# Reordering the run-up of the first attention stage of an eight-core, four-layer kernel

### What is the reference?

```python
x = x + _L0_xattn_ref(_layernorm(x), ctx_2048, Wq, Wk, Wv)      # x: 16 x 100 x 256, ctx: 16 x 1444 x 256
...
q = x @ Wq.T                                                    # 32 heads of 8
k_raw = context @ Wk.T
v_raw = context @ Wv.T
kv = jnp.concatenate([k_raw, v_raw], axis=-1).reshape(b, m, 32, 8, 2)
k, v = kv[..., 0], kv[..., 1]                                   # then heads before tokens
q, k = _rmsnorm(q), _rmsnorm(k)
attn = softmax(einsum('bhnd,bhmd->bhnm', q, k) * 8 ** -0.5)
out = einsum('bhnm,bhmd->bhnd', attn, v)
```

### Which lines change?

- The context of batch 0 is loaded as its first four tiles and then the rest, and the weights `Wkv` ahead of both; the expert weights go ahead of the small router weights.
- The values' tile loses its padding (9 columns for a head instead of 32), so it needs no clears but the column of ones; `qbd` is cleared one batch at a time, the second behind tile 1. VectorE clears two banks of PSUM instead.
- Only batch 0's queries are made ready ahead of the tiles. Batch 1's are normalised and split at steps 1 and 5, turned at step 8, and placed by GpSimd after tile 10.
- The scale is found in two phases, for weights and batch 0 after step 3, for batch 1 after step 7; batch 1's sum of squares is taken in four quarters.
- 8 tiles instead of 6 are projected in float32. The order in which pieces of the context are split changes, and each lowered part is made in two halves.
- 16 warm-up matmuls instead of 2 at the start, which wait for the float32 identity only; fewer later.

```diff
-WARM_START = 2
+WARM_START = 16
...
-        gpsimd.memset(vs[:, VS // 2:], 0.0).then_inc(cleared, 1)
-        gpsimd.memset(self.qbd[:].bitcast(F32), 0.0).then_inc(cleared, 1)
-        pool.wait_ge(cleared, 3)
         gpsimd.memset(vs[:, :, :, HD0:HD0 + 1], 1.0).then_inc(cleared, 1)
+        self.clear(0)
+    def clear(self, b):
+        self.k.nc.gpsimd.memset(self.qbd[:, b].bitcast(F32), 0.0).then_inc(self.cleared, 1)
...
-        vector.memset(self.vs[:, 0:VS // 2], 0.0).then_inc(self.cleared, 1)
+        for bank in self.sums_banks:
+            vector.memset(self.k.psum[:, bank, 0:4 * S], 0.0).then_inc(self.flushed, 1)
...
     def pe(self, pe):
-        pe.wait_ge(self.ident_ready, 2)
+        pe.wait_ge(self.ident_ready, 1)
...
 PIECE = 4
-SPLITS = [(0, 1), (0, 2), (1, 0), (1, 1), (1, 2), (0, 0)]
-SPLIT_STEPS = [3, 4, 6, 9, 12, 15]
+SPLITS = [(0, 2), (1, 0), (1, 1), (1, 2), (0, 0), (0, 1)]
+QUARTERS = 4
+SUMS_STEP = 3
+SCALE_STEP = (3, 7)
+TURN_STEP = 8
+PLACES_STEP = 10
+WEIGHTS_STEP = 5
+HIGH_STEPS = [6, 9, 11, 13, 15, 17]
+LOW_STEPS = [[7, 7], [10, 11], [12, 13], [14, 15], [16, 17], [18, 19]]
...
+        self.k.nc.gpsimd.tensor_scalar(self.Wkv_parts[:, 0], self.Wkv[:], self.ups[:, 1:2], None, ALU.mult).then_inc(self.wh_ready, 1)
...
+        pool.wait_ge(self.scales_ready, b + 1)
...
-    def low(self, dve, n):
+    def low(self, dve, n, w):
-        src, hi, lo = self.piece(b, p)
+        src, hi, lo = (a[:, w] for a in self.piece(b, p))
...
-    def pe_turn(self, pe):
+    def pe_turn(self, pe, b):
         k = self.k
-        for b in range(B):
-            pe.wait_ge(self.qs_ready, b + 1)
-            flat = self.qs[:, b].rearrange("p h s d -> p (h s d)")
-            for g in range(G0):
-                last = k.nc.tensor.transpose(self.psum16[:, b, g * P:g * P + S], flat[:, g * P:(g + 1) * P], k.ident16[0:S, 0:S])
-            last.then_inc(self.qt_done, 1)
+        pe.wait_ge(self.qs_ready, b + 1)
+        flat = self.qs[:, b].rearrange("p h s d -> p (h s d)")
+        to = k.psum[:, self.QT[b], :].bitcast(F16)
+        for g in range(G0):
+            for rows in stripes(P):
+                last = k.nc.tensor.transpose(to[rows, g * P:g * P + S], flat[:, g * P + rows.start:g * P + rows.stop], k.ident16[0:S, 0:S])
+        last.then_inc(self.qt_done, 1)
...
+        act.wait_ge(self.cleared, 2)
+        act.wait_ge(self.qt_done, 1)
+        for h in range(DVE_SPREADS, 4):
+            rows = slice(32 * h, 32 * h + 32)
+            last = self.k.nc.scalar.activation(self.place(0, h), self.turned(0)[rows], ACT.Copy)
+        last.then_inc(self.qbd_ready, 1)
...
+    def dve_turned(self, dve):
+        dve.wait_ge(self.qt_done, 2)
+        self.k.nc.vector.tensor_copy(self.turned1[:], self.turned(1)).then_inc(self.turned_ready, 1)
+    def pool_places(self, pool):
+        pool.wait_ge(self.turned_ready, 1)
+        for h in range(4):
+            self.k.nc.gpsimd.tensor_copy(self.place(1, h), self.turned1[32 * h:32 * h + 32]).then_inc(self.placed, 1)
+            pool.wait_ge(self.placed, h + 1)
+        pool.sem_inc(self.qbd_ready, 1)
...
-        pool.wait_ge(cleared, 4)
+        pool.wait_ge(cleared, 2)
         for n in range(NT):
             squares(n)
             values(n)
-            if n == 2:
+            if n == 1:
+                start.clear(1)
+                pool.wait_ge(cleared, 3)
+            if n == WEIGHTS_STEP:
                 parts.weights_high(pool)
-            if n in SPLIT_STEPS:
-                parts.high(pool, SPLIT_STEPS.index(n))
+            if n == PLACES_STEP:
+                pool.wait_ge(v_ready, n + 1)
+                queries.pool_places(pool)
+            if n in HIGH_STEPS:
+                parts.high(pool, HIGH_STEPS.index(n))
...
+            if n == PIECE:
+                pe.wait_ge(ctx_in[1], 16)
+            for phase in range(B):
+                if n == SCALE_STEP[phase] + 1:
+                    pe.wait_ge(parts.logs_ready, phase + 1)
...
+            if n == TURN_STEP + 1 - LT:
+                pe.wait_ge(queries.turned_ready, 1)
...
-            if n == 0 and r == 0:
-                pe.wait_ge(queries.qbd_ready, 2 * B)
-                pe.wait_ge(parts.roots_ready, 1)
+            if t == 0 and r == 0:
+                pe.wait_ge(queries.qbd_ready, 2 + b)
...
+                if n == 0:
+                    pe.wait_ge(queries.qn_ready, B)
...
-                        k.psum[32 * h:32 * h + 32, PV + g // 4, (g % 4) * S:(g % 4 + 1) * S],
+                        k.psum[32 * h:32 * h + HD0 + 1, PV + g // 4, (g % 4) * S:(g % 4 + 1) * S],
...
-        keep_warm(k, KT, 3)
-        queries.pe_project(pe, ln.xt_ready)
+        keep_warm(k, KT, 2)
+        queries.pe_project(pe, ln.xt_ready, start.flushed)
         project(0)
-        keep_warm(k, KT, 8)
-        queries.pe_turn(pe)
-        keep_warm(k, KT, 7)
+        queries.pe_turn(pe, 0)
+        keep_warm(k, KT, 1)
         for s in range(NT + LO):
             step(s)
             if s == 1:
-                parts.scale_pe(pe, queries.SCALES)
-                keep_warm(k, SC, 4)
-            if s == 2:
-                keep_warm(k, SC, 6)
+                keep_warm(k, KT, 2)
+            if s in SCALE_STEP:
+                pe.wait_ge(raw_ready, s + 1)
+                parts.scale_pe(pe, SCALE_STEP.index(s), KV)
+            if s == TURN_STEP:
+                pe.wait_ge(kt_ready, s + 1 - LT)
+                queries.pe_turn(pe, 1)
...
-                if r == 0 and s == 0:
-                    queries.act_sums(act, (0,))
                 if r == 0 and 1 < s <= NT:
                     norm(s - 1)
+                if r == 0 and s - 1 in SCALE_STEP:
+                    parts.scale_act(act, SCALE_STEP.index(s - 1), KV)
+                if r == 2 and 0 <= s - SUMS_STEP < QUARTERS:
+                    quarter(s - SUMS_STEP)
...
-        queries.act_norms(act)
+        queries.act_square(act, 0)
+        queries.act_norm(act, 0)
+        queries.act_square(act, 1)
+        act.wait_ge(wkv_in, 16)
+        parts.squares(act, 1, Wkv[:], wide_scratch[:, 0:4 * D].rearrange("p (w n) -> p w n", w=DC))
+        queries.act_places(act)
+        norm(0)
+        queries.act_norm(act, 1)
+        act.wait_ge(ctx_in[0], 16)
+        act.wait_ge(ctx_in[1], 16)
+        parts.squares(act, 0, ctxT[:, 0], wide_scratch[:, 0:DC * M].rearrange("p (w m) -> p w m", w=DC))
+        act.wait_ge(parts.sums_ready, 2)
         for s in range(NT + LO):
             step(s)
-            if s == 0:
-                norm(0)
-                queries.act_sums(act, (B, 1))
-            if s == 1:
-                queries.act_places(act)
...
+            if s == 1:
+                queries.dve_sums(dve, 1)
+            if s == LT:
+                keys_out(0)
             if s < NT:
                 out(s)
-            if s >= LT and s - LT < NT:
+            if s > LT and s - LT < NT:
                 keys_out(s - LT)
+            if s == 0:
+                queries.dve_places(dve)
             if 0 < s <= NT:
                 split(s - 1)
...
+            if s == 1:
+                queries.dve_normalise(dve, 1)
...
-            if s == 3:
+            if s - 1 in SCALE_STEP:
+                parts.scale_dve(dve, SCALE_STEP.index(s - 1))
+            if s == WEIGHTS_STEP:
+                queries.dve_split(dve, 1)
+            if s == WEIGHTS_STEP + 1:
                 parts.weights_low(dve)
-            if s - 1 in SPLIT_STEPS:
-                parts.low(dve, SPLIT_STEPS.index(s - 1))
+            if s == TURN_STEP:
+                queries.dve_turned(dve)
+            for n, steps in enumerate(LOW_STEPS):
+                for w in range(DC):
+                    if steps[w] == s:
+                        parts.low(dve, n, w)
...
-        queries.dve_parts(dve)
+        k.nc.vector.memset(parts.ones[:], 1.0).then_inc(parts.ones_ready, 1)
+        queries.dve_sums(dve, 0)
+        queries.dve_normalise(dve, 0)
+        queries.dve_split(dve, 0)
         for s in range(NT + LO):
             step(s)
-            if s == 1:
-                queries.dve_places(dve)
...
-    vs = sb("vs", [P, VS, H0, 32])
+    vs = sb("vs", [P, VS, H0, HD0 + 1])
...
-        for b in range(B):
-            if b == 1:
-                sp.dma_start(Wkv[:], WkvT_dram.rearrange("(c p) n -> p c n", p=P)).then_inc(wkv_in, 16)
-            sp.dma_start(ctxT[:, b, :, :], ctxT_dram[b].rearrange("(c p) m -> p c m", p=P)).then_inc(ctx_in[b], 16)
+        sp.dma_start(Wkv[:], WkvT_dram.rearrange("(c p) n -> p c n", p=P)).then_inc(wkv_in, 16)
+        for n, (b, at) in enumerate(((0, slice(0, MOFF[PIECE])), (0, slice(MOFF[PIECE], M)), (1, slice(0, M)))):
+            sp.dma_start(ctxT[:, b, :, at], ctxT_dram[b].rearrange("(c p) m -> p c m", p=P)[:, :, at]).then_inc(ctx_in[n], 16)
+        for n in range(SLOTS):
+            weights.load(sp)
         for Wr, dram in zip(k.Wr, Wr_drams):
```

(127 more changed lines are left out.)

54 lines of the change are left out of this document (20 added, 34 removed).

### What did one profiled run look like?

One profiled execution on the slowest core, in us unless ns is written; L12 is line 12 of the kernel. 1 busy time (PEld: TensorE's weight loads), 2 busy tenths in 40 slices (PEclk: granted clock), 3 DMA queues, 4 the chain that ended last, 5 costly groups with the idle time before them and its releaser, 6 DMA issues.

```text
span 639.7 us, 15983 instructions; the slowest of 8 cores (632.4 to 639.7 us)
## 1 busy us (share of the span) xinstructions
PE 595.4 (93%) x6721; PEld 465.8 (73%) x6721; DVE 434.6 (68%) x1023; ACT 321.5 (50%) x643; POOL 101.4 (16%) x132
## 2 busy tenths in 40 slices
PE   4899999999999999999899999999999999999995
PEld 3557777778996899454577786555777789998585
DVE  5798887656436455897888786987888855435315
ACT  3667876783223223675655564856555533224310
POOL 4264441110320033000000000000000003751000
PEclk9999999999999999999999999999999999999887
DMA  8930000000469225200000000000000001558000
GB/s 242 297 98 4 4 5 4 4 5 1 144 219 320 69 99 199 98 2 1 0 1 3 1 2 0 2 1 1 1 1 2 1 2 53 196 179 216 28 1 13
DMA packets 17328, 40.23 MB, mean 63 GB/s; under 512 B 1922, under 2 KB 12038, under 8 KB 17002
## 3 DMA queue, kind: packets, MB, share of 16 engines
q1 hardware_dynamic: 17258, 39.22, 19.5%
HBM read 39.01 MB, written 0.20 MB: 61 GB/s over the span
## 4 chain that ended last, share of the span: by engine, by line
PE 75%; ACT 11%; DVE 10%; issue 3%; POOL 0%; DVEq 0%; ACTq 0%; POOLq 0%
PE psum L936 11%; PE psum L1714 8%; PE psum L1655 6%; PE psum L943 6%; PE psum L603 5%; PE psum L589 5%; ACT g_pr L1815 5%; PE psum L1738 4%; PE psum L559 4%; PE psum L1724 3%; PE psum L1313 2%; PE psum L1751 2%; PE psum L1334 2%; PE psum L1674 2%; PE psum L1701 2%
## 5 line engine op out<-in xcount | busy, mean ns | idle before, releaser
L1001 POOL TENSOR_TENSOR m_h<-m_hu,m_WB 128x200 f32<-128x200 f32 x56 | 37.0, 664 | 397.3 <-ACT m_WB L989 354.1
L672 ACT ACTIVATE a_pr<-psum 128x800 f32<-128x800 f32 (+1 forms) x96 | 77.0, 834 | 19.5 <-PE psum L589 17.9
L936 PE MATMUL psum<-XT,W 128*128 128x200 f32 x448 | 84.8, 334 | 0.0
L1826 ACT ACTIVATE g_pt<-psum 128x500 f16<-128x500 f32 (+1 forms) x96 | 44.4, 499 | 66.2 <-PE psum L1724 66.2
L1714 PE MATMUL psum<-g_KT,g_QT 128*100 128x512 f16 (+1 forms) x288 | 64.6, 369 | 12.3 <-ACT g_pr L1815 11.7
L936 PEld LDWEIGHTS psum<-XT,W 128*128 128x128 f32 x448 | 75.4, 190 | 0.1
L1655 PE MATMUL psum<-g_Wkv,ctx_parts 128*128 128x512 f16 (+1 forms) x288 | 68.4, 379 | 0.0
L1918 DVE TENSOR_TENSOR g_pt<-psum,g_pt 128x500 f16<-128x500 f32 (+1 forms) x96 | 51.6, 567 | 17.5 <-ACT g_pt L1826 17.4
L1906 DVE TENSOR_REDUCE g_mx<-psum 100x1 f32<-100x512 f32 (+1 forms) x96 | 58.4, 654 | 5.3 <-PE psum L1714 4.6
L1714 PEld LDWEIGHTS psum<-g_KT,g_QT 128*100 128x100 f16 x288 | 33.8, 124 | 38.5 <-ACT g_pr L1815 17.2
L603 PE MATMUL psum<-a_pr,h_vs 128*32 128x100 f32 (+1 forms) x1536 | 56.9, 250 | 1.1 <-issue 0.8
(11 more groups left out here) (275 smaller groups left out, 991.8 us busy)
## 6 DMA issues: line engine op xcount, KB each, us to landing
W<-in_L_W SPq DMA_DIRECT2D x28, 768.0 KB, 5.4
c_values<-in_ctx SPq DMA_DIRECT2D x4, 1280.0 KB
h_ctxT<-in_ctxT SPq DMA_DIRECT2D x2, 1444.0 KB, 12.8
g_Wq<-in_L_Wq SPq DMA_DIRECT2D x1, 2048.0 KB, 18.6
g_Wo<-in_L_Wo SPq DMA_DIRECT2D x1, 2048.0 KB, 22.7
c_values<-in_ctx SPq DMA_DIRECT2D x8, 82.0 KB
h_Wkv<-in_L_WkvT SPq DMA_DIRECT2D x1, 512.0 KB, 11.8
g_raw<-in_L_Wk SPq DMA_DIRECT2D x1, 512.0 KB, 7.5
```

Of the source, the lines that this page charges most:

```text
L672: nc.scalar.activation(pr[0:m, n % 2, r, :, :], k.psum[0:m, bank:bank + 2, 0:4 * S], ACT.Exp).then_inc(exp_done, 1)
L936: last = nc.tensor.matmul(k.psum[:, at + c % BUF, 0:T], weights.gate_up(first + c, n, w), k.XT[:, w, :], start=(w == 0), stop=(w == DC - 1))
L1826: last = nc.scalar.activation(hi, src, ACT.Copy)
```

### How fast was the old version?

| | before |
|---|---|
| time, median of 3 runs | 637.79 us (636.75 to 640.74) |
| profiled execution, its own time | 641.96 us |
| span of its slowest core (core 3) | 639.7 us |
| spans of the eight cores | 632.4 to 639.7 us |
| mean granted TensorE clock, by core | 0.981 to 0.998 |
| busy share of the span: TensorE, its weight load, VectorE, ScalarE, GpSimd | 93%, 73%, 68%, 50%, 16% |
| share of the chain that ended last: TensorE, ScalarE, VectorE, issue | 75%, 11%, 10%, 3% |

### What was expected?

Run-up bound by waits over VectorE, ScalarE and a transfer, then streaming tiles by full TensorE (5.00 of 5.00 us). Gain 10.0 - 0.8 - 1.5 = 7.7, less 0.5: 7.2; 637.8 - 7.2 = 630.6 us, range 626 to 635.5.

### Did it help?

The edit cost 1.1% of the run time.

| | before | after |
|---|---|---|
| time, median of 4 runs | 639.26 us (636.75 to 642.93) | 648.59 us (645.23 to 649.24) |
| ratio of after to before | | 1.0106, 95% interval 1.0069 to 1.0142 |
| span of the profiled core | 639.7 us (core 3) | 646.7 us (core 2) |
| spans of the eight cores | 632.4 to 639.7 us | 639.0 to 646.7 us |
| first scores on that core | 30.53 us | 21.80 us |

What follows compares the result with a forecast made beforehand.

Steps and rivals of the forecast that it cites:

- The run-up brings the first scores to 20 to 21 us, 10 us earlier.: Run-up of the first attention stage: first scores move from 30.53 to 20 to 21 us, a gain of 10 us.
- The scale no longer stands ahead of the first scores.: Run-up: the scale for both batches no longer precedes the first scores; counted inside the 10 us, without its own size.
- The lowered halves later fit nearly.: Streaming tiles: lowered halves made after the three tight VectorE steps nearly fit; no loss was put on them.
- 0.5 us for stalls on GpSimd, which places the second batch's queries.: Streaming tiles: stalls on GpSimd, which now also places the second batch's queries, lose another 0.5 us.
- the warm-up at the start: Run-up: sixteen warm-up matmuls may end after the normalised input, about 0.5 us, counted inside the 10 us.
- 0.8 us for two more float32 tiles: Streaming tiles: two more tiles projected in float32, 1.72 against 1.30 us each, lose 0.8 us in all.
- 1.5 us for VectorE's steps 5 to 7: Three successive steps with under 0.5 us VectorE slack in five: quarter sums, weights' lowered part, first context piece's; 1.5 us lost.
- The strongest way to the other side: Streaming tiles: GpSimd's placing and added VectorE work stall some ten steps by a microsecond each, ending at 639 us; slower 0.05.

### Why was the prediction wrong?

It said 630.6 us, 7.2 us faster, and gave slower a chance of 0.05. Measured were 648.59 us against 639.26, 1.1% slower. It added up a gain of 10 us in the run-up and losses of 2.8 us behind it, on the reading that what the run-up gives back shifts all later work. The gain was 8.7 us and the losses were 16: TensorE, full while tiles stream in the kernel before, was made to wait there. Below, the next stage's start is that of its first expert matmul, in the mean of the cores: 153.6 us before, 160.9 in the changed kernel.

- *The run-up brings the first scores to 20 to 21 us, 10 us earlier.* Nearly right: 21.80 us against 30.53, 8.7 us. The two small instructions of the statistics take 0.75 us and not 2.56, the first projection starts at 10.61 us and not at 14.10.
- *The scale no longer stands ahead of the first scores.* True, but the sum has no cost for its new place, and here the first step failed. The prediction asked what the scale no longer held up and not what it would hold up in its new place. Its sum sits in the bank of the projections, so tiles 4 and 8 wait for ScalarE's logarithm, 2.34 and 1.67 us on every core. With the sum in another bank alone the next stage started 2.6 us earlier, although new stops of 1.2 to 4.5 us came on all eight cores.
- *The lowered halves later fit nearly.* This is the step that cost most. They fit by their durations, 0.74 us each, and not by their places: the second half for tile 12 stood at the end of the step ahead of its use, where the kernel before had made that piece five tiles ahead. TensorE waited 3.69 to 3.72 us for it on every core. With that half moved by one step, and nothing else, the next stage started 4.3 us earlier; with the placing of the queries moved as well, 5.5 us.
- *0.5 us for stalls on GpSimd, which places the second batch's queries.* The placing takes 3.98 us and stretches VectorE's instructions beside it: two subtractions take 1.94 us in place of 0.76. Left out, it gave 2.6 us. Put after tile 12, it cost no more than some 0.7 us, by an estimate from the kernel without it.
- *The clock* was not in the sum at all, other than for the warm-up at the start. Behind the waits of tiles 4, 8 and 12 the granted clock fell, on seven, four and eight of the eight cores, and the projection behind took up to 3.60 us in place of 1.92 in float32 and 2.75 in place of 1.48 from the parts. With TensorE's waits filled by matmuls nobody reads, the next stage started 4.2 us earlier, though each wait was as long. This overlaps with what moving the waits gave.
- *0.8 us for two more float32 tiles, 1.5 us for VectorE's steps 5 to 7.* With the three waits gone, seven cores lost 1.5 to 3.2 us in another wait, for instructions behind large loads, told below; the core without it lost 3.1 us of its lead from tile 5 (32.6 us against 40.4 before) to tile 8 (50.2 against 54.9). Less the 0.8 that leaves 2.3 against the 1.5. This is a remainder: no run shows that all of it is VectorE's.
- *The strongest way to the other side*, a microsecond in each of ten steps and 639 us: the direction was right, the form and the size were not. Half of the loss came with three steps, and the time was 648.59 us.

The main cause of the measured outcome is that the change put three things a projection needs directly ahead of it: two logarithms and a lowered half, which TensorE waited for 2.34, 1.67 and 3.72 us and behind which its clock was down. With all three moved, and the placing with them, the next stage started at 152.95 us in place of 160.9 (153.6 in the kernel before), and the kernel ran at 0.9945 of the time before (0.9909 to 0.9980) where the change as made ran at 1.0106. That is 7.9 of the 16 us lost. Even so only 0.6 us of 8.7 was left: 1.5 to 3.2 us on seven of the cores went to the wait for instructions, 2.3 us to what is left for VectorE's steps, 0.8 us to float32; some 2 us behind tile 12 were not told apart.

The Trainium skill, SBUF — State Buffer, Who interferes with whom, says that a VectorE instruction with two SBUF inputs contends with a GpSimd instruction that reads SBUF. The rows agree in part: the subtraction of 0.38 us, which reads two such tiles, took 0.97 us each beside the placing, but its usual 0.38 us beside GpSimd's making of a high part, which reads SBUF as well.

### What carries over to other kernels?

In a pipeline with one full engine, moving work out of the run-up pays only if each moved piece keeps its distance from its first use: write down for each the step that makes it and the step that needs it, and leave more than one step between them, since the makers' instructions can take two to four times their usual time beside another engine (1.94 us in place of 0.76, 1.92 in place of 0.48 here). A small result that borrows a bank of a full engine's stream makes that stream wait for its reader; give it to a bank whose next write comes late. Count a wait of TensorE with the slow stretch behind it.

### What was not expected of the hardware?

- TensorE stopped for 1.1 to 4.5 us, most often in the middle of a group of matmuls with no condition between them and marked issue, while large loads ran: at 29 to 40 us with the loads of the second context there, at 65 to 74 us, on all eight cores, when the loads were moved there. It waited for its own instructions. The trace has a DMA queue of instructions with packets of 16,384 bytes, and each such stop of over 0.8 us ends 1.2 to 1.5 us after one of them has landed. With the three waits moved and the loads early, on core 0 the packet had landed at 36.12 us and TensorE went on at 37.63. On seven cores a stop stands ahead of the same matmul, the 471st of the trace; on the eighth the packet had landed at 33.96 us and there was no stop. With the loads late the stops lie 126 or 127 matmuls apart. That the packet is late because of the loads is what moving them shows; at which of the DMA's steps it is held up, no run shows. The Trainium skill, Runtime: NRT & Kernel Launch, Instruction fetch mechanics, says that the sequencer fetches its instructions in blocks through a DMA queue of its own and that the cost is mostly hidden. The trace agrees on the blocks and the queue, but not on a hidden cost beside such loads. In the changed kernel these stops are nearly absent (one of 0.87 us): its TensorE came to the 471st matmul at 37.9 to 40.3 us, behind a packet that had landed at 36.1 to 38.9, and not at 35.5 us as the core without a stop did. So a stream that is made faster can run into its own instruction loads.
- Equal waits did not cost equal clock. Behind tile 4's wait, the same 2.34 us on every core, the projection took 1.92 us on core 6 and 3.60 us on core 7; behind tile 8's, 1.67 us, four cores took 1.48 us and four 2.75; behind tile 12's, 3.72 us, all eight took 2.75. The full and the half level, 2.4 and 1.2 GHz, are in the pair of 1.48 and 2.75 us for the same 24 matmuls. The Trainium skill, TensorE: Matmul & The Clock Gate, Part 1: The HAM clock gate, gives these two levels for the clock gate. The trace agrees as far as it shows a mean over a stretch: 0.66 of the full clock in the ten microseconds around tile 12's projection on a core of the changed kernel, and 1.00 with the wait ahead of it filled.
